# Leaky ReLU of the attention scores: the sum on TensorE, the positive part on ScalarE

## The chip, the cores and the metric

The program runs on one core of one Trainium2 chip. The metric is the device time of one execution, in microseconds (us). The kernel before took 1510.3 us, the median of three runs (1502.32 to 1512.88).

## The reference

The input is 128 graphs of 64 nodes with 256 features each, and a 0/1 adjacency matrix per graph. The features are normalised and pass three attention layers and a last map. One attention layer is

```
si = x @ attn_w[l, :d]
sj = x @ attn_w[l, d:]
scores = si[:, :, None] + sj[:, None, :] + attn_b[l]
scores = jnp.where(scores >= 0, scores, 0.2 * scores)
scores = jnp.where(mask, scores, -jnp.inf)
attn = jax.nn.softmax(scores, axis=-1)
agg = jnp.einsum('bij,bjd->bid', attn, x)
h = layernorm(x + agg, g1[l], beta1[l])
ff = jax.nn.gelu(h @ W1[l] + b1[l], approximate=False) @ W2[l] + b2[l]
x = layernorm(h + ff, g2[l], beta2[l])
```

The change touches the third and fourth of these lines, and the place where the mask comes in.

## The kernel before

**Tiling.** Two graphs fill the 128 partitions, and R = 4 such pairs make a group of 512 rows. There are 16 groups, each with L = 3 layers, so 48 units of work. A unit is one layer of one group. TEAM = 4 groups take turns: in turn j the four groups of a team run their first layer in four successive turns, then their second, then their third. A turn is one call of `body(B, j)`, and each engine has its own `body`. Twelve turns (TURN) are one round of a team.

**Stages in a turn.** In one turn the engines work on several units at once. `now` is the unit in its feed-forward part. `w` is the one after it, which gets its mix with the attention weights, its first layer norm and the transpose into `ht`. `s` is the next one, which gets its scores and its softmax. `v` is the unit before `now`, in its second layer norm. A turn is cut into C = 8 chunks (c = 0 to 7), the eight column blocks of the hidden layer. In each chunk TensorE does `first_product` (L885, six products 512 wide) and, three chunks later, `second_product` (L898, twelve products 256 wide). ScalarE does the Gelu (L564) and a half-precision copy (L568). VectorE does the low half `act_lo` (L832). Everything else is written by hand between the chunks, and this written order is the order of each engine's queue. An engine that waits holds up all that is written behind it.

**The scores before.** VectorE reduces the dot products s_i and s_j (L710, chunks 0 and 1). GpSimd puts s_j on a diagonal (`diag`, L472). TensorE multiplies it by a block matrix of ones (L963, chunk 2), so that `ps_s` has s_j spread over the rows of each graph. VectorE, in chunk 3 and behind the residual sum `y` (L745), adds s_i and the mask `off` in four instructions of 64 columns (L753), takes max(0.2 t, t) (L757), the row maximum (L760) and subtracts it (L762, `shifted`). Behind that come the statistics of `y` (L683) and the end of chunk 3: `act_lo` (L832), the aggregation (L690) and `var` (L692). ScalarE takes the exponential in chunk 4 (L597), which needs another table than the Gelu, so a table is loaded ahead of it and another behind it.

**ScalarE's order around the change.** In chunk 3: the first half of `h` (L551), Gelu and copy, the second half of `h` (L588). In chunk 4: Gelu and copy, the exponential. In chunk 5: Gelu and copy, then the layer norm of `y` (L602, four instructions). In chunk 6: the two copies into `ht` (L557), Gelu and copy. VectorE's low half of `ht` (L789) follows, and without both halves TensorE can't begin the next turn.

**GpSimd's order.** `diag` (L472), in four of twelve turns the sum `x_again` (L478, 1024 columns), the reciprocal root of the first layer norm (L451), the product `hb` (L490, 1024 columns) once both halves of `h` are there, the root for `y` (L451), the second `hb` (L496), and the four steps that end a unit's x (L513, L517).

**PSUM.** `ps_s` holds the scores and later in the same turn (chunk 5) one half of the transposes of `h`, so TensorE waits there until the scores were read.

Of the kernel before, what the change touches and what calls it, by code (L numbers as in the profile page):

```python
# [32 lines left out]
ALU = mybir.AluOpType  # L33
# [3 lines left out]
P = 128  # L37
N = 64
# [7 lines left out]
R = 4  # L46
# [50 lines left out]
def gnn_block(nc, x, adj, adjt_g, attn_w, attn_b, w1, b1, w2, b2, g1, g1_row, beta1, beta1_row, g2, beta2, wl, lab, out):  # L97
# [7 lines left out]
    with ctx:  # L105
# [52 lines left out]
        s_ij = sb("s_ij", [P, 2, 2, R])  # L158
        dots_junk = sb("dots_junk", [P, 2, D])
        diag = sb("diag", [P, R, N])  # L160
        score = sb("score", [P, R, N])
        leaky = sb("leaky", [P, R, N])
        row_max = sb("row_max", [P, R])
        shifted = sb("shifted", [P, R, N])
# [81 lines left out]

        dots_ready = sem("dots_ready")
        diag_ready = sem("diag_ready")
        spread = sem("spread")
        scored = sem("scored")  # L250
        leaked = sem("leaked")
        max_ready = sem("max_ready")
        shift_ready = sem("shift_ready")
# [168 lines left out]
        def _(pool):  # L422
# [32 lines left out]
            def body(B, j):  # L455
                a2, v, now, w, s, e = (Unit(B, j + i, U) for i in (-2, -1, 0, 1, 2, 3))
                if e.starts():
                    n = e.group()
                    pool.wait_ge(in_var, n * 2 + 2)

                    wait(pool, in_ready, (n - 1) * R)
                    scale_and_shift(LN_IN[e.j % 2], in_rstd, n * 2 + 1)
                if j == -1:

                    pool.wait_ge(rows_in, 16 * 5)
                    nc.gpsimd.tensor_tensor(c1_r[:, :, :], c1_r[:, :, :], b2_r[:, :, :], ALU.add).then_inc(c1_ready, 1)
                    pool.wait_ge(c1_ready, 1)
                if s.there():

                    pool.wait_ge(dots_ready, s.done(2 * R, 2 * R))  # L470
                    wait(pool, spread, s.done(1))
                    nc.gpsimd.tensor_tensor(diag[:, :, :], delta[:, :].unsqueeze(1).to_broadcast([P, R, N]),  # L472
                                            s_ij[:, s.j % 2, 1, :].unsqueeze(2).to_broadcast([P, R, N]), ALU.mult).then_inc(diag_ready, 1)
                if v.ends():

                    g = v.group()
                    pool.wait_ge(x_again_loaded, g * 16 + 16)
                    nc.gpsimd.tensor_tensor(x_again[:, :, :], x_again[:, :, :], rows_of(beta2_r, L - 1), ALU.add).then_inc(x_again_ready, 1)  # L478
                if a2.ends():
                    g = a2.group()  # L480
                    pool.wait_ge(last_var, g * 2 + 2)
                    scale_and_shift(LN_LAST, last_rstd, g * 2 + 1)
                if w.there():

                    pool.wait_ge(u_var, w.done(2, 2))
                    scale_and_shift(LN_U, u_rstd, w.done(2, 1))
                if w.there():
                    pool.wait_ge(h_ready, w.done(R, R))
                    wait(pool, y_ready, upto(v, 2))
                    nc.gpsimd.tensor_tensor(hb[w.j % 2][:, :, :], h[:, :, :], rows_of(g1_r, w.p), ALU.mult).then_inc(hg_ready, 1)  # L490
                if v.there():
                    pool.wait_ge(y_var, v.done(2, 2))
                    scale_and_shift(LN_Y, y_rstd, v.done(2, 1))
                if w.there():
                    pool.wait_ge(hg_ready, w.done(1, 1))
                    nc.gpsimd.tensor_tensor(hb[w.j % 2][:, :, :], hb[w.j % 2][:, :, :], rows_of(c1_r, w.p), ALU.add).then_inc(hb_ready, 1)  # L496
                if now.fixed and B == 0 and j == 1:

                    pool.wait_ge(rows_scaled, 2)
                if v.there():  # L500


                    if v.p < L - 1:
                        to, rest = xs[j % 3], rows_of(beta2_r, v.p)

                        wait(pool, u_ready, upto(now, R))
                    else:
                        to, rest = x2[v.j % 2], x_again[:, :, :]
                        wait(pool, result_ready, (v.group() - 1) * 2)
                    for i in range(2):  # L510
                        half_rows = slice(2 * i, 2 * i + 2)
                        pool.wait_ge(xn_ready, v.done(R, R // 2 * (i + 1)))
                        nc.gpsimd.tensor_tensor(to[:, half_rows, :], xn[:, half_rows, :], rows_of(g2_r, v.p, 2), ALU.mult).then_inc(xg_ready, 1)  # L513
                        pool.wait_ge(xg_ready, v.done(2, i + 1))
                        if v.p == L - 1 and i == 0:
                            pool.wait_ge(x_again_ready, v.group() + 1)
                        nc.gpsimd.tensor_tensor(to[:, half_rows, :], to[:, half_rows, :], rest[:, half_rows, :], ALU.add).then_inc(x_ready, 1)  # L517
# [4 lines left out]
        def _(act):  # L522
# [21 lines left out]
            def body(B, j):  # L544
                a3, a2, v, now, w, s, e = (Unit(B, j + i, U) for i in (-3, -2, -1, 0, 1, 2, 3))
                for c in range(C):
# [38 lines left out]
                    if c == 3 and w.there():  # L585

                        for r in HALVES[1]:
                            nc.scalar.activation(h[:, r, :], u[:, r, :], ACT.Identity, bias=shift[:, LN_U, r:r + 1],  # L588
                                                 scale=rstd[:, LN_U, r:r + 1]).then_inc(h_ready, 1)
                    if c == 4 and s.there():  # L590

                        act.wait_ge(shift_ready, s.done(1, 1))
# [42 lines left out]
        def _(dve):  # L635
# [59 lines left out]
            def body(B, j):  # L695
                a3, a2, v, now, w, s, e = (Unit(B, j + i, U) for i in (-3, -2, -1, 0, 1, 2, 3))
                for c in range(C):
# [41 lines left out]
                    if tail_step:  # L739
# [3 lines left out]
                        for i in range(2):  # L743
# [1 line left out]
                            nc.vector.scalar_tensor_tensor(out=y[:, 2 * i:2 * i + 2, :], in0=ps_f[i][:, :, :], scalar=1.0 / (SA * SW),  # L745
                                                           in1=hb[v.j % 2][:, 2 * i:2 * i + 2, :], op0=ALU.mult,
                                                           op1=ALU.add).then_inc(y_ready, 1)
                    if c == 3 and s.there():

                        dve.wait_ge(spread, s.done(1, 1))  # L750
                        dve.wait_ge(off_ready, s.group() + 1)
                        for r in range(R):
                            nc.vector.scalar_tensor_tensor(out=score[:, r, :], in0=ps_s[:, r * N:(r + 1) * N],  # L753
                                                           scalar=s_ij[:, s.j % 2, 0, r:r + 1], in1=off[s.j % TEAM][:, r, :],
                                                           op0=ALU.add, op1=ALU.add).then_inc(scored, 1)
                        dve.wait_ge(scored, s.done(R, R))
                        nc.vector.scalar_tensor_tensor(out=leaky[:, :, :], in0=score[:, :, :], scalar=SLOPE, in1=score[:, :, :],  # L757
                                                       op0=ALU.mult, op1=ALU.max).then_inc(leaked, 1)
                        dve.wait_ge(leaked, s.done(1, 1))
                        nc.vector.tensor_reduce(row_max[:, :], leaky[:, :, :], AX_X, ALU.max).then_inc(max_ready, 1)  # L760
                        dve.wait_ge(max_ready, s.done(1, 1))
# [108 lines left out]
        def _(pe):  # L870
# [43 lines left out]
            def body(B, j):  # L914
                a3, a2, v, now, w, s, e = (Unit(B, j + i, U) for i in (-3, -2, -1, 0, 1, 2, 3))
                for c in range(C):
# [23 lines left out]
                    if c == 1 and w.there():  # L940
# [12 lines left out]
                        for r in range(R):  # L953
                            mm = nc.tensor.matmul(ps_a[r // 2][:, r % 2, :], pt[:, r, :], xs[w.j % 3][:, r, :], start=True, stop=True)
                            if r % 2:
                                mm.then_inc(mixed, 1)
                    if c == 2 and s.there():

                        pe.wait_ge(diag_ready, s.done(1, 1))
                        wait(pe, ht_lo_ready, upto(now, K))  # L960
                        if a3.ends():
                            pe.wait_ge(rt_lo_ready, a3.group() * K + K)
                        nc.tensor.matmul(ps_s[:, 0:R * N], blocks[:, :], diag[:, :, :].rearrange("p r n -> p (r n)"),  # L963
                                         start=True, stop=True).then_inc(spread, 1)
                    if c in (3, 4) and a3.ends():
                        g = a3.group()

# [14 lines left out]
                    if c == 5 and w.there():  # L982

                        pe.wait_ge(h_ready, w.done(R, R))
                        wait(pe, scored, upto(s, R))
                        wait(pe, pt_ready, upto(w, 1))
                        if a3.ends():
                            pe.wait_ge(rt_lo_ready, a3.group() * K + K)
# [67 lines left out]
```

## Time and profile before

| | |
|---|---|
| median of three runs | 1510.3 us (1502.32 to 1512.88) |
| the profiled execution's own time | 1507.29 us |
| its span, from the first to the last instruction | 1505.5 us |
| TensorE matmul busy | 1338.5 us, 89% |
| VectorE busy | 1292.6 us, 86% |
| ScalarE busy | 1018.9 us, 68% |
| GpSimd busy | 780.5 us, 52% |
| mean granted TensorE clock | 0.984 |

Durations come from the one profiled execution. In the timeline a row gives the start in us from the span's start, the time in us, the engine, the line of the kernel, the operation, what it writes and reads, and in brackets the idle time of the engine ahead of it with the engine that ended it. Rows of equal instructions in a row are merged (x4). A busy time can contain waiting: an instruction that has started and can't get at the memory is shown as busy.

### The profile page before, as it was taken

How to read it: one execution, taken by the hardware profiler on the slowest of the kernel's cores; microseconds unless marked ns; L12 is line 12 of the kernel's file. 1: busy time of each engine (PE TensorE's matmuls, PEld its weight loads, DVE VectorE, ACT ScalarE, POOL GpSimd, SP SyncE). 2: the span in 40 equal slices, each digit the busy share in tenths (PEclk: the TensorE clock that was granted, in tenths of full speed). 3: DMA queues.
4: the chain of work that ended last, by engine and by line, in shares of the span. 5: the costliest groups of instructions: out<-in, count | busy, mean ns of one | idle time of the engine just before them, and what ended most of it. 6: DMA issues, size and time to landing. Idle time of an engine off the chain costs nothing.

```text
span 1505.5 us, 26811 instructions
## 1 busy us (share of the span) xinstructions
PE 1338.5 (89%) x8768; PEld 919.1 (61%) x8768; DVE 1292.6 (86%) x3560; ACT 1018.9 (68%) x1677; POOL 780.5 (52%) x627
## 2 busy tenths in 40 slices
PE   5898888887988999898988999899898899999996
PEld 4566666554655766665655666566565576666653
DVE  6788788789998888788999788787999987878865
ACT  3577767776765776767866567768776677676752
POOL 2444645665543554655655345547655456465643
PEclk9999999999999999999999999999999999999998
DMA  7100100011100100001110010001110000000011
GB/s 252 47 1 1 42 1 1 19 53 40 39 22 15 46 2 1 1 22 32 46 42 22 15 39 1 1 1 39 42 40 33 15 15 1 1 1 22 22 37 62
DMA packets 42331, 42.82 MB, mean 28 GB/s; under 512 B 10800, under 2 KB 38480, under 8 KB 42192
## 3 DMA queue, kind: packets, MB, share of 16 engines
q1 hardware_dynamic: 42192, 41.09, 8.8%
q8 instruction: 73, 1.20, 0.3%
q14 instruction: 66, 0.54, 0.1%
HBM read 32.69 MB, written 8.39 MB: 27 GB/s over the span
## 4 chain that ended last, share of the span: by engine, by line
DVE 41%; ACT 23%; issue 21%; PE 8%; POOL 5%; DMA 1%; DVEq 0%; ACTq 0%; SPq 0%; POOLq 0%
DVE act_lo L832 11%; DVE stats L683 6%; DVE dots_junk L710 5%; ACT y L602 4%; ACT act L564 4%; DVE u L733 3%; DVE stage L777 3%; ACT L564 3%; DVE ht L789 3%; ACT L597 3%; POOL rstd L451 3%; PE ps_h L885 2%; ACT u L588 2%; PE ps_f L898 2%; ACT expd L597 2%
## 5 line engine op out<-in xcount | busy, mean ns | idle before, releaser
L885 PE MATMUL ps_h<-ht,w_hi 128*128 128x512 f16 x1536 | 460.6, 382 | 50.0 <-DVE ht L789 44.0
L898 PE MATMUL ps_f<-w_hi,act_hi 128*128 128x256 f16 x1536 | 422.4, 275 | 42.1 <-DVE y L745 42.0
L564 ACT ACTIVATE act<-ps_h,b_f 128x512 f32<-128x512 f32 x384 | 260.6, 679 | 244.0 <-PE ps_h L885 243.0
L898 PE MATMUL ps_f<-w_lo,act_hi 128*128 128x256 f16 x1536 | 421.8, 275 | 0.0
L898 PE MATMUL ps_f<-w_hi,act_lo 128*128 128x256 f16 x1536 | 421.7, 275 | 0.0
L832 DVE SCALAR_TENSOR_TENSOR act_lo<-act,act_hi 128x512 f16<-128x512 f32 x384 | 330.3, 873 | 12.8 <-ACT act_hi L568 8.2
L885 PE MATMUL ps_h<-ht,w_lo 128*128 128x512 f16 x768 | 292.8, 381 | 0.0
L451 POOL TENSOR_TENSOR rstd<-var,half 128x4 f32<-128x4 f32 x128 | 153.8, 1202 | 259.6 <-DVE neg_mean L693 259.6
L568 ACT ACTIVATE act_hi<-act 128x512 f16<-128x512 f32 x384 | 242.0, 630 | 27.4
L885 PEld LDWEIGHTS ps_h<-ht,w_hi 128*128 128x128 f16 x1536 | 148.7, 98 | 159.4 <-ACT act L564 28.2
L490 POOL TENSOR_TENSOR hb<-u,g_r 128x1024 f32<-128x1024 f32 x48 | 130.7, 2722 | 165.7 <-ACT u L588 165.7
L898 PEld LDWEIGHTS ps_f<-w_hi,act_hi 128*128 128x128 f16 x1536 | 151.1, 98 | 99.7 <-issue 33.2
L898 PEld LDWEIGHTS ps_f<-w_lo,act_hi 128*128 128x128 f16 x1536 | 151.4, 99 | 40.7 <-issue 0.6
L898 PEld LDWEIGHTS ps_f<-w_hi,act_lo 128*128 128x128 f16 x1536 | 151.4, 99 | 18.6
L472 POOL TENSOR_TENSOR diag<-delta,s_ij 128x256 f32<-128x256 f32 x48 | 40.3, 839 | 195.1 <-DVE s_ij L710 192.4
L789 DVE SCALAR_TENSOR_TENSOR ht<-ps_s,ht 128x512 f16<-128x512 f32 x48 | 32.8, 682 | 126.1 <-ACT ht L557 126.1
L551 ACT ACTIVATE u<-u,shift,rstd 128x256 f32<-128x256 f32 x96 | 52.4, 593 | 126.4 <-POOL shift L453 126.4
L885 PEld LDWEIGHTS ps_h<-ht,w_lo 128*128 128x128 f16 x768 | 75.6, 98 | 91.9 <-issue 2.2
L496 POOL TENSOR_TENSOR hb<-hb,c_r 128x1024 f32<-128x1024 f32 x48 | 118.0, 2458 | 0.2
L710 DVE CUSTOM_DVE_ANT_0 dots_junk<-xs,attn_r,attn_b_r 128x256 f32<-128x256 f32 x192 | 105.5, 549 | 2.3 <-issue 2.3
L602 ACT ACTIVATE y<-y,shift,rstd 128x256 f32<-128x256 f32 x192 | 99.0, 586 | 10.0 <-POOL shift L453 10.0
L692 DVE TENSOR_SCALAR var<-mv 128x4 f32<-128x4 f32 x128 | 100.9, 788 | 4.4
(107 smaller groups left out, 2247.1 us busy)
## 6 DMA issues: line engine op xcount, KB each, us to landing
x_in<-in_x SPq DMA_DIRECT2D x16, 512.0 KB, 4.3
stage<-in_x SPq DMA_DIRECT2D x16, 512.0 KB, 4.0
out<-stage SPq DMA_DIRECT2D x32, 256.0 KB, 2.2
stage<-in_w SPq DMA_DIRECT2D x6, 1024.0 KB, 8.7
adjt_in<-in_adj_t SPq DMA_DIRECT2D x32, 128.0 KB, 2.7
adj_in<-in_adj SPq DMA_DIRECT2D x16, 128.0 KB, 3.9
attn_r<-in_attn_w SPq DMA_DIRECT2D x1, 768.0 KB, 5.1
stage<-in_wl SPq DMA_DIRECT2D x1, 512.0 KB, 4.0
```

Of the source, the lines that this page charges most:

```text
L451: nc.gpsimd.tensor_tensor(rstd[:, ln, :], var[:, ln, :], half[:, :], ALU.pow).then_inc(done, 1)
L490: nc.gpsimd.tensor_tensor(hb[w.j % 2][:, :, :], h[:, :, :], rows_of(g1_r, w.p), ALU.mult).then_inc(hg_ready, 1)
L496: nc.gpsimd.tensor_tensor(hb[w.j % 2][:, :, :], hb[w.j % 2][:, :, :], rows_of(c1_r, w.p), ALU.add).then_inc(hb_ready, 1)
L564: nc.scalar.activation(act32[:, c % RING, :], ps_h[c % 2][:, :], ACT.Gelu, bias=b1_f[:, now.p, c:c + 1], scale=1.0 / (SA * SW)).then_inc(a ...
L568: nc.scalar.activation(act_hi[:, c % RING, :], act32[:, c % RING, :], ACT.Copy, scale=SA).then_inc(act_hi_ready, 1)
L602: nc.scalar.activation(xn[:, r, :], y[:, r, :], ACT.Identity, bias=shift[:, LN_Y, r:r + 1], scale=rstd[:, LN_Y, r:r + 1]).then_inc(xn_read ...
L683: nc.vector.bn_stats(stats[:, ln, r, :], of[:, r, :]).then_inc(done, 1)
L692: nc.vector.tensor_scalar(var[:, ln, :], mv[:, ln, :, 1], eps, scale, ALU.add, ALU.mult).then_inc(var_done, 1)
L710: nc.vector.tensor_tensor_reduce(dots_junk[:, i, :], xs[s.j % 3][:, r, :], attn_r[:, s.p, i, :], 1.0 / SA, attn_b_r[:, s.p:s.p + 1] if i = ...
L832: nc.vector.scalar_tensor_tensor(out=act_lo[:, chunk % RING, :], in0=act32[:, chunk % RING, :], scalar=SA, in1=act_hi[:, chunk % RING, :], ...
L885: mm = nc.tensor.matmul(ps_h[c % 2][:, :], a[:, v.p, k, c * P:(c + 1) * P], ht[v.j % 2][:, b, k, :], start=(k == 0 and n == 0), stop=(k == ...
L898: mm = nc.tensor.matmul(ps_f[r // 2][:, r % 2, :], a[:, c % RING, r * P:(r + 1) * P], b[:, v.p, c, :], start=(c == 0 and r % 2 == 0 and n ...
```

## The change

The sum s_i + off is made by GpSimd in one new instruction (`si_off`) behind `diag`. TensorE's product with the block matrix moves from chunk 2 to chunk 3 and stays open, and a second product, with the identity matrix, adds `si_off` to it, so `ps_s` holds the whole score t. ScalarE, at the end of chunk 3, writes `positive` = relu(0.8 t). VectorE, now in chunk 4 instead of 3, writes `leaky` = 0.2 t + positive out of `ps_s`, and goes on with the row maximum and `shifted` as before. The four instructions of L753 and the old L757 are gone. The statistics of `y` and the end of chunk 3 now stand ahead of the scores on VectorE. The transposes of `h` wait for `leaky`.

```diff
@@ GpSimd, behind diag
+                    pool.wait_ge(off_ready, s.group() + 1)
+                    nc.gpsimd.tensor_tensor(si_off[:, :, :], off[s.j % TEAM][:, :, :],
+                                            s_ij[:, s.j % 2, 0, :].unsqueeze(2).to_broadcast([P, R, N]), ALU.add).then_inc(si_off_ready, 1)
@@ ScalarE, behind the second half of h (L588)
+                    if c == 3 and s.there():
+                        act.wait_ge(spread, s.done(1, 1))
+                        wait(act, leaked, s.done(1))
+                        nc.scalar.activation(positive[:, :, :].rearrange("p r n -> p (r n)"), ps_s[:, 0:R * N], ACT.Relu,
+                                             scale=1.0 - SLOPE).then_inc(positive_ready, 1)
@@ VectorE
-                    if c == 3 and s.there():
-                        dve.wait_ge(spread, s.done(1, 1))
-                        dve.wait_ge(off_ready, s.group() + 1)
-                        for r in range(R):
-                            nc.vector.scalar_tensor_tensor(out=score[:, r, :], in0=ps_s[:, r * N:(r + 1) * N],
-                                                           scalar=s_ij[:, s.j % 2, 0, r:r + 1], in1=off[s.j % TEAM][:, r, :],
-                                                           op0=ALU.add, op1=ALU.add).then_inc(scored, 1)
-                        dve.wait_ge(scored, s.done(R, R))
-                        nc.vector.scalar_tensor_tensor(out=leaky[:, :, :], in0=score[:, :, :], scalar=SLOPE, in1=score[:, :, :],
-                                                       op0=ALU.mult, op1=ALU.max).then_inc(leaked, 1)
+                    if c == 4 and s.there():
+                        dve.wait_ge(positive_ready, s.done(1, 1))
+                        nc.vector.scalar_tensor_tensor(out=leaky[:, :, :], in0=ps_s[:, 0:R * N].rearrange("p (r n) -> p r n", r=R), scalar=SLOPE,
+                                                       in1=positive[:, :, :], op0=ALU.mult, op1=ALU.add).then_inc(leaked, 1)
@@ TensorE
-                    if c == 2 and s.there():
+                    if c == 3 and s.there():
...
                         nc.tensor.matmul(ps_s[:, 0:R * N], blocks[:, :], diag[:, :, :].rearrange("p r n -> p (r n)"),
-                                         start=True, stop=True).then_inc(spread, 1)
+                                         start=True, stop=False)
+                        pe.wait_ge(si_off_ready, s.done(1, 1))
+                        nc.tensor.matmul(ps_s[:, 0:R * N], ident[:, :], si_off[:, :, :].rearrange("p r n -> p (r n)"),
+                                         start=False, stop=True).then_inc(spread, 1)
...
-                        wait(pe, scored, upto(s, R))
+                        wait(pe, leaked, upto(s, 1))
```

## Rows read from the trace of the kernel before

**Rows 1.** The page's first part: busy time, share of the span, instructions.

```profile
PE 1338.5 (89%) x8768; PEld 919.1 (61%) x8768; DVE 1292.6 (86%) x3560; ACT 1018.9 (68%) x1677; POOL 780.5 (52%) x627
```

**Rows 2.** Waits: who waited for whom: total us, times, longest us.

```profile
DVE ht L789 <- ACT ht L557: 126.1, 34, 4.0
```

**Rows 3.** Timeline of ScalarE in one turn, around 905 to 917 us.

```profile
905.11 1.09 ACT L551 ACTIVATE u<-u,shift,rstd 128x256 f32<-128x256 f32 x2 [2.73 <-POOL shift L453]
...
907.42 1.07 ACT L588 ACTIVATE u<-u,shift,rstd 128x256 f32<-128x256 f32 x2
908.40 0.67 ACT L564 ACTIVATE act<-ps_h,b_f 128x512 f32<-128x512 f32 x1
...
909.84 1.28 ACT L597 ACT_TABLE_LOAD   x1
...
916.78 0.57 ACT L557 ACTIVATE ht<-ps_s 128x512 f16<-128x512 f32 x1
```

**Rows 4.** Timeline of VectorE in the same turn.

```profile
904.84 0.85 DVE L753 SCALAR_TENSOR_TENSOR score<-ps_s,s_ij,off 128x64 f32<-128x64 f32 x4
905.73 0.43 DVE L757 SCALAR_TENSOR_TENSOR leaky<-score 128x256 f32<-128x256 f32 x1
906.19 0.42 DVE L760 TENSOR_REDUCE row_max<-leaky 128x4 f32<-128x256 f32 x1
906.64 0.43 DVE L762 TENSOR_TENSOR shifted<-leaky,row_max 128x256 f32<-128x256 f32 x1
...
917.39 0.69 DVE L789 SCALAR_TENSOR_TENSOR ht<-ps_s,ht 128x512 f16<-128x512 f32 x1 [3.96 <-ACT ht L557]
```

**Rows 5.** Timeline of GpSimd in the same turn.

```profile
903.78 1.02 POOL L451 TENSOR_TENSOR rstd<-var,half 128x4 f32<-128x4 f32 x1 [3.90 <-DVE neg_mean L693]
...
908.58 2.75 POOL L490 TENSOR_TENSOR hb<-u,g_r 128x1024 f32<-128x1024 f32 x1 [3.50 <-ACT u L588]
```

**Rows 6.** Timeline of VectorE and of GpSimd near 46 us.

```profile
46.69 1.14 DVE L796 TENSOR_TENSOR adj_f<-adj_in,delta 128x256 f32<-128x256 int32 x1
...
45.19 2.35 POOL L490 TENSOR_TENSOR hb<-u,g_r 128x1024 f32<-128x1024 f32 x1 [2.19 <-ACT u L588]
```

**Rows 7.** One line's instructions (L796, L789, L472): duration ns min/median/max, first and last start.

```profile
L796 DVE TENSOR_TENSOR adj_f<-adj_in,delta x16: 411/418/1135, 17.1 to 1148.4; 128x256 f32<-128x256 int32 x16
L789 DVE SCALAR_TENSOR_TENSOR ht<-ps_t,ht x48: 673/680/682, 51.5 to 1434.0; 128x512 f16<-128x512 f32 x48
L472 POOL TENSOR_TENSOR diag<-delta,s_ij x48: 612/920/1003, 22.9 to 1387.9; 128x256 f32<-128x256 f32 x48
```

**Rows 8.** Groups by line and shape, ScalarE: busy us, mean ns, idle before.

```profile
L597 ACT ACTIVATE expd<-shifted,ln_sp 64x256 f32<-64x256 f32 x96 | 48.5, 506 | 5.4 <-DVE shifted L762 3.6
L578 ACT ACTIVATE pt<-ps_t 128x512 f32<-128x512 f32 x48 | 27.8, 578 | 4.3 <-PE ps_t L931 4.3
```

**Rows 9.** Timeline of ScalarE near 55 us.

```profile
55.06 1.28 ACT L564 ACT_TABLE_LOAD   x1 [6.05 <-PE ps_h L885]
```

**Rows 10.** Timeline of TensorE: a spread, and the wait in chunk 3.

```profile
736.29 0.59 PE L963 MATMUL ps_s<-diag,blocks 128*128 128x256 f32 x2
736.72 0.27 PE L898 MATMUL ps_f<-w_hi,act_hi 128*128 128x256 f16 x1
...
904.39 0.28 PE L898 MATMUL ps_f<-w_hi,act_hi 128*128 128x256 f16 x1 [0.43 <-DVE y L745]
```

**Rows 11.** Timeline of VectorE and GpSimd in turns where VectorE doesn't idle.

```profile
733.53 2.35 POOL L478 TENSOR_TENSOR stage<-stage,beta_r 128x1024 f32<-128x1024 f32 x1
...
735.23 1.20 DVE L832 SCALAR_TENSOR_TENSOR act_lo<-act,act_hi 128x512 f16<-128x512 f32 x1
...
825.91 5.30 DVE L777 TENSOR_SCALAR stage<-adjt_h,labels 128x512 f16<-128x512 f16 x4
```

**Rows 12.** Timeline of TensorE; then stretches: length, busy PE, PEld, DVE, ACT, POOL, PEclk, DMA share, GB/s.

```profile
709.04 0.40 PE L898 MATMUL ps_f<-w_hi,act_hi 128*128 128x256 f16 x1 [4.02 <-DVE y L745]
...
706.00:713.00 7.00, 3.96 (x16) 2.40 (x17) 6.83 (x24) 4.62 (x10) 1.21 (x2) 0.61 0.01 4
```

More of the change, by code:

```diff
@@ L160, in gnn_block @@
         diag = sb("diag", [P, R, N])
-        score = sb("score", [P, R, N])
+        si_off = sb("si_off", [P, R, N])
+        positive = sb("positive", [P, R, N])
         leaky = sb("leaky", [P, R, N])
@@ L248, in gnn_block @@
         diag_ready = sem("diag_ready")
+        si_off_ready = sem("si_off_ready")
+        positive_ready = sem("positive_ready")
         spread = sem("spread")
-        scored = sem("scored")
         leaked = sem("leaked")
```

## The prediction

> **What bounds the kernel now.** I read the busy shares first [rows 1]. TensorE and VectorE look like the bound, ScalarE looks free. That is an average over two kinds of turn, so I read the waits next. VectorE waited for ScalarE's copies into `ht` 34 times, 126.1 us in all [rows 2]. So in 34 of the 48 turns VectorE arrives early at L789 and stands idle, 3.96 us in the turn shown [rows 4]. I then read the timelines of such a turn. ScalarE runs with no gap worth naming from the first half of `h` at 905.11 to `ht` at 916.78 [rows 3]. From there VectorE leads (L789, `act_lo`, the dot products, the mix, the first layer norm), then GpSimd's root, and the turn closes. The score instructions lie in VectorE's idle part of the turn and ScalarE's work lies on the chain. In the other turns, some 13, those with the last map, the one-hot matrices or the loads of a new team, VectorE is the bound.
>
> **What the change removes.** On VectorE four additions, from 904.84 to 905.73, so 0.89 us a turn [rows 4]. The new `leaky` reads PSUM and one tile in SBUF; I take it at the 0.46 us step of the old one (906.19 less 905.73). Over 48 turns VectorE loses 43 us of work. In the 34 turns that buys nothing, since it only adds to the 3.96 us of idle.
>
> **What ScalarE gains.** One Relu over 128x256 from PSUM, in the chain. Nearest row: the exponential of as many columns, 506 ns [rows 8]; L588's end (908.49) lies 0.09 behind the next start [rows 3], so the step is 0.41 us. Bounds: the copy of twice the width from PSUM takes 578 ns, so not more than a step of 0.49; from below I allow 0.3, as half the columns must be cheaper than 0.49. The Relu needs the table that is there: L610 and L618 use it between Gelus. By the Trainium skill, ScalarE: Activation LUTs, section "What ACT_TABLE_LOAD costs", an ACTIVATE with one pointer operand takes about 280 ns and 0.833 ns per column, here 493 ns; the sum would change by under 1 us.
>
> **The new wait, and what stands behind it.** This is the larger term. `shifted` was ready at 907.07 and the table load ahead of the exponential began at 909.84 [rows 3, 4]: 2.8 us of slack. Now VectorE waits for `positive`. It starts at 908.40, ends near 908.9. `leaky`, `row_max` and `shifted` follow at about 908.96, 909.42 and 909.88. But the end of L588 at 908.49 also releases GpSimd's `hb` product, which starts at 908.58 [rows 5]. So `shifted` now begins inside it. What happens to a `tensor_tensor` with both inputs in SBUF that starts inside this very instruction is in the trace: L796, of the same size, takes 411 to 418 ns elsewhere and 1.14 us at 46.69, ending at 47.83, 0.29 behind L490's end at 47.54 [rows 6, 7]. `leaky` and `row_max` aren't held: forms with one input from PSUM, as L789, stay within 673 to 682 ns in all 48 turns, with GpSimd's L513 and L517 beside it [rows 7]. L490 takes 2.35 us where VectorE leaves it alone [rows 6], so it ends at 910.93 and `shifted` at 911.22. The table load doesn't start ahead of the wait: at 55.06 it comes behind 6.05 us of waiting for TensorE [rows 9]. So the exponential's load begins at about 911.28 instead of 909.84. That is 1.44 us; the Relu's own 0.41 lies inside it. In the early and late turns the same reckoning gives 1.50. I take 1.45 us, and since ScalarE is without gaps down to `ht`, and L602, L513, L517 hang on it too, the turn grows by all of it: 34 x 1.45 = **+49 us**.
>
> **TensorE.** The spread takes 0.43 us (736.29 to 736.72), and the second product as much [rows 10]. Chunk 2 loses 0.43, chunk 3 gets 0.86. Ahead of the second product of chunk 3 TensorE waits 0.43 us for `y` anyway, 0.6 from the last issue [rows 10]. Nothing on the path; 20.6 us of busy time. Should that cover go, 0.43 x 48 = 21 us is its price. `ps_s` is needed back by the transposes in chunk 5; `leaky` is done at 909.4, the transposes come at about 910.2: no wait.
>
> **GpSimd.** `si_off` is another instruction of `diag`'s size, 0.61 to 1.00 us [rows 7]. In the 34 turns it lies in the 3.90 us of idle behind `diag` [rows 5] and costs nothing. In 16 turns L478 stands behind it, and VectorE's `act_lo` runs into L478 (1.20 us instead of 0.69) [rows 11]. L478 shifts by 0.57, and `act_lo` with it: 16 x 0.5 = **+8 us**.
>
> **The turns that VectorE bounds.** It loses 0.89 us of work, but the wait for `positive` and then for L490 gives most of that back. Laid out on the four kinds of such a turn: at 708 us nothing (-0.1), since a Gelu waits for TensorE there; at 741 us -0.2, since `act_lo` was behind L490 before too; at 778 us -0.9, where ScalarE's later `ht` becomes the limit; at 813 us about -2.3. There four one-hot instructions take 5.30 us at 825.91 because they meet GpSimd's L513 and L517 one after another [rows 11]; with those 1.45 us later they pass ahead of them in about 1.1 us, and the dot products then wait for x. Three of each kind: -3.5 x 3 = **-10 us**. Such meetings can as well turn out worse, so I allow -25 to +12.
>
> **Sum.** 1505.5 + 49 + 8 - 10 = 1552.5 us of span, and 1.8 us around it (1507.29 less 1505.5) give 1554 us. The profiled execution lies 3 us under the median of the runs, well inside their spread; I say **1554 us**.
>
> **Rivals.**
> *Only the Relu counts* (12%): `shifted` isn't held by L490. It would then end at 910.30, the load begin at 910.36, 0.52 us late: 34 x 0.52 = 18, with 8 and some -6: 1527 us. Against it stands L796 [rows 6].
> *Faster, VectorE's work is the bound* (6%): each turn gets shorter by the 0.89 us, 48 x 0.89 = 43 us: 1464 us. It decides if ScalarE had slack of 1.4 us between 905 and 917, that is if `ht` were waited for by nobody. The 34 waits speak against it [rows 2], the 86% for it [rows 1]. The Trainium skill, Perfetto Trace Analysis, section "Optimizing Scalar/DVE Operations", says that moving work to ScalarE may make sense where VectorE is saturated, and this would be that case.
> *No change* (7%): the meetings in the VectorE-bound turns, and others that I can't see, give back far more than 10 us: 1500 to 1520 us.
> *TensorE's clock* (5%): the wait for `ht` grows by up to 1.45 us. A gap of 4.02 us ahead of 709.04 was followed by a granted clock of 0.61 over 706 to 713, that is a stretch at 1.2 GHz [rows 12]. Were it so in each of the 34 turns, the 6.2 us of TensorE work from the turn's start to the mix, with 1 us to spare, would double: over 5 us a turn, 1700 us and more. The waits of TensorE for `ht` before left no such mark: the clock's mean over the span is 0.984.
> The forecast itself gets 70%.
>
> **The numbers.** The main case with the bounds of its terms (1.3 to 1.6 us a turn, GpSimd 0 to 16, the VectorE-bound turns -25 to +12) spans about 1528 to 1585. The range reaches down to 1520 to take in the Relu-only case, and up to 1588. About 1% is what a measurement of this kernel tells from no change, here 1495 to 1525. Faster by more: 7%. Within: 11%, the no-change case and the lower half of the Relu-only one. Slower: 82%.
>
> **What would show it.** `shifted` with a mean near 1.7 us instead of 0.42, ending 0.29 behind L490; L490 at 2.35. The exponential's table load idle ahead of it by about 1 us, waiting for `shifted`. The period of the light turns 28.3 instead of 26.8 us. VectorE's busy time down by less than 43 us, since `shifted` gives back. Idle at `leaky`, waiting for `positive`. No wait of TensorE for `si_off`. I am wrong if `shifted` stays at 0.42 us, or if VectorE's waits for `ht` (126.1 us) shrink instead of growing.

## The result and the profile after

The changed kernel takes 1525.1 us, the median of four runs (1523.94 to 1525.62), against 1509.2 us for the kernel before in the same series. The ratio is 1.011, with a 95% interval of 1.0089 to 1.0131: 1.1% slower. The profiled execution took 1523.94 us, its span is 1522.1 us, 16.6 us above the span before. The forecast was 1554 us: the direction came, a third of the amount.

The page of the kernel after, its busy times:

```profile
PE 1364.6 (90%) x8864; PEld 940.9 (62%) x8864; DVE 1254.1 (82%) x3368; ACT 1032.5 (68%) x1725; POOL 779.1 (51%) x675
```

VectorE has 38.5 us less to do than in [rows 1], TensorE 26 more. The waits of the kernel after (who waited for whom: total us, times, longest us):

```profile
DVE ht L794 <- ACT ht L562: 124.5, 33, 4.3
DVE leaky L762 <- ACT positive L599: 61.6, 48, 4.8
```

In total the wait for `ht` is what it was [rows 2]: it grew from 3.96 to 4.29 us in a light turn (one of the 34 in which VectorE idles most) and shrank by 1.5 to 1.7 us in each of six others. VectorE's saved time turned into a new wait, for `positive`, in every turn. The 38.5 us are also not the four additions alone. In the kernel before, GpSimd's `hb` product held VectorE's small instruction `var` (1.92 us at 909.43, ending 0.02 us behind `hb`); in the kernel after it holds `shifted` instead. The group of `var` before and after:

```profile
L692 DVE TENSOR_SCALAR var<-mv 128x4 f32<-128x4 f32 x128 | 100.9, 788 | 4.4
```

```profile
L703 DVE TENSOR_SCALAR var<-mv 128x4 f32<-128x4 f32 x128 | 23.8, 186 | 4.4
```

Other groups of the kernel after (busy us, mean ns, idle before):

```profile
L767 DVE TENSOR_TENSOR shifted<-leaky,row_max 128x256 f32<-128x256 f32 x48 | 71.3, 1485 | 1.6
...
L477 POOL TENSOR_TENSOR si_off<-off,s_ij 128x256 f32<-128x256 f32 x48 | 29.2, 609 | 0.0
...
L599 ACT ACTIVATE positive<-ps_s 128x256 f32<-128x256 f32 x48 | 17.3, 361 | 2.2 <-PE ps_s L971 2.2
```

`shifted` takes 1485 ns where it took 0.43 us [rows 4]. It is held, as forecast. Now the timelines of the turn that answers to [rows 3 to 5]: ScalarE, then VectorE, then GpSimd (start us, us, engine, line):

```profile
917.25 1.08 ACT L593 ACTIVATE u<-u,shift,rstd 128x256 f32<-128x256 f32 x2
918.23 0.36 ACT L599 ACTIVATE positive<-ps_s 128x256 f32<-128x256 f32 x1
918.50 0.68 ACT L569 ACTIVATE act<-ps_h,b_f 128x512 f32<-128x512 f32 x1
919.28 0.63 ACT L573 ACTIVATE act_hi<-act 128x512 f16<-128x512 f32 x1
919.93 1.28 ACT L608 ACT_TABLE_LOAD   x1
921.22 1.04 ACT L608 ACTIVATE expd<-shifted,ln_sp 64x256 f32<-64x256 f32 x2
...
919.54 1.51 DVE L767 TENSOR_TENSOR shifted<-leaky,row_max 128x256 f32<-128x256 f32 x1
...
918.40 2.37 POOL L495 TENSOR_TENSOR hb<-u,g_r 128x1024 f32<-128x1024 f32 x1 [3.50 <-ACT u L593]
```

`shifted` ends at 921.05, 0.28 behind `hb`'s end at 920.77. But the table load began at 919.93, 1.12 us ahead of that end. It ran during the wait, and the exponential follows it with no gap, 0.17 us after `shifted`. What the turn lost is the Relu's step, 918.50 less 918.23 = 0.27 us: light turns went from 26.84 to 27.12 us and from 27.75 to 28.02. The cover is almost used up: in nearly all light turns the exponential starts 0.09 to 0.18 us after the end of `shifted`, and in e1, where ScalarE does wait for it, 0.10 us lie between that end and ScalarE's next start.

**Where the 16.6 us are**, turn by turn. A turn is taken here from the start of one unit's `u` on VectorE to the start of the next unit's, and it is named by its place among the twelve of a team (0 to 11). Most light turns are those of places 3 to 9. Places 3 to 9 (28 light turns): +8.2 us, of which 28 x 0.27 = 7.6. Place 10 (4 turns): +4.9, four Relus and `si_off` ahead of `x_again`, with 1.75 in the last. Places 11, 0, 1 and 2 (15 turns): +5.1, of which 1.9 in the last turn of place 2. The last stretch gives 1.8 back. These are single profiled executions, and the kernel before alone ran in 1502.32 to 1512.88 us. The light turns agree within 0.04 us between two such executions, the one-hot turns (places 11, 0, 1 and 2) don't: see e2.

### The profile page after: what moved, and what is told of

The parts are those of the page before. It is cut to its first block, busy times and chain, and to the rows that moved or that the text cites. A ratio compares the mean times of both kernels' runs of the same rounds, so it can differ in the third digit from the quotient of the medians.

```text
span 1522.1 us, 26916 instructions
## 1 busy us (share of the span) xinstructions
PE 1364.6 (90%) x8864; PEld 940.9 (62%) x8864; DVE 1254.1 (82%) x3368; ACT 1032.5 (68%) x1725; POOL 779.1 (51%) x675
## 4 chain that ended last, share of the span: by engine, by line
DVE 33%; ACT 23%; issue 18%; PE 16%; POOL 7%; DMA 1%; ACTq 0%; DVEq 0%; SPq 0%; POOLq 0%
DVE act_lo L837 9%; PE ps_f L903 5%; PE ps_h L890 5%; DVE dots_junk L721 5%; ACT act L569 4%; ACT y L613 4%; DVE stage L782 4%; DVE stats L694 4%; POOL rstd L453 3%; ACT u L593 3%; ACT L569 3%; DVE ht L794 3%; ACT L608 3%; DVE u L744 2%; ACT expd L608 2%
## 5 line engine op out<-in xcount | busy, mean ns | idle before, releaser
L837 DVE SCALAR_TENSOR_TENSOR act_lo<-act,act_hi 128x512 f16<-128x512 f32 x384 | 346.8, 916 | 11.7 <-ACT act_hi L573 7.1
L453 POOL TENSOR_TENSOR rstd<-var,half 128x4 f32<-128x4 f32 x128 | 145.6, 1137 | 227.9 <-DVE neg_mean L704 227.9
L890 PEld LDWEIGHTS ps_h<-ht,w_hi 128*128 128x128 f16 x1536 | 148.3, 99 | 165.2 <-ACT act L569 31.4
L903 PEld LDWEIGHTS ps_f<-w_hi,act_hi 128*128 128x128 f16 x1536 | 151.7, 99 | 99.5 <-issue 31.4
L495 POOL TENSOR_TENSOR hb<-u,g_r 128x1024 f32<-128x1024 f32 x48 | 113.2, 2357 | 165.6 <-ACT u L593 165.6
L794 DVE SCALAR_TENSOR_TENSOR ht<-ps_s,ht 128x512 f16<-128x512 f32 x48 | 32.7, 682 | 124.5 <-ACT ht L562 124.5
L501 POOL TENSOR_TENSOR hb<-hb,c_r 128x1024 f32<-128x1024 f32 x48 | 114.4, 2383 | 0.2
L518 POOL TENSOR_TENSOR xs<-y,g_r 128x512 f32<-128x512 f32 x64 | 89.6, 1401 | 45.7 <-ACT y L613 45.7
```

The lines of the kernel that those rows point to most:

```text
L453: nc.gpsimd.tensor_tensor(rstd[:, ln, :], var[:, ln, :], half[:, :], ALU.pow).then_inc(done, 1)
L794: nc.vector.scalar_tensor_tensor(out=ht[w.j % 2][:, 1, k, :], in0=ps_k[k][:, :], scalar=SA, in1=ht[w.j % 2][:, 0, k, :], op0=ALU.mult, op1 ...
L837: nc.vector.scalar_tensor_tensor(out=act_lo[:, chunk % RING, :], in0=act32[:, chunk % RING, :], scalar=SA, in1=act_hi[:, chunk % RING, :], ...
L890: mm = nc.tensor.matmul(ps_h[c % 2][:, :], a[:, v.p, k, c * P:(c + 1) * P], ht[v.j % 2][:, b, k, :], start=(k == 0 and n == 0), stop=(k == ...
L903: mm = nc.tensor.matmul(ps_f[r // 2][:, r % 2, :], a[:, c % RING, r * P:(r + 1) * P], b[:, v.p, c, :], start=(c == 0 and r % 2 == 0 and n ...
```

## The experiments

Each ratio below is to the kernel before, timed in the same series, with its 95% interval.

Theory A, after this reading: the load runs ahead of the wait, so the blocked `shifted` costs nothing in a light turn. Rival: the load waits, and something else gave the time back.

**e1: the exponential's wait for `shifted` ahead of the load.** In the kernel after, the load went ahead of the wait that is written first, which stays with the ACTIVATE. The same three waits in another order:

```diff
-                        act.wait_ge(shift_ready, s.done(1, 1))
                         wait(act, p_turned, s.done(1))
                         wait(act, sum_ready, s.done(1))
+                        act.wait_ge(shift_ready, s.done(1, 1))
```

> The changed kernel with one thing changed: on ScalarE the three waits of the exponential are written in another order, shifted last. In the trace of the changed kernel only the first written wait (that for shifted) sits on the exponential itself, behind the table load. Theory L (the load runs while shifted is late, and hides it): now the wait stands ahead of the load, the load starts at the end of shifted, some 1.2 us later in each of the 34 turns that ScalarE bounds, and the time is 1525 + 34 x 1.2 - some 7 = about 1559 us, near the 1554 that was predicted. Rival W (the load waited all along, and shifted is late by only 0.3 us): no change, 1525 us.

Measured: 1544.6 us, ratio 1.023 [1.0213, 1.0247]. ScalarE in a light turn of this kernel:

```profile
928.36 1.28 ACT L608 ACT_TABLE_LOAD   x1 [1.23 <-DVE shifted L767]
929.65 1.04 ACT L608 ACTIVATE expd<-shifted,ln_sp 64x256 f32<-64x256 f32 x2
```

The load now idles 1.23 us for `shifted`. Light turns take 28.35 and 29.27 us, 1.5 us above the kernel before: this is the 1.45 us of the prediction. So that wait was priced right, and it doesn't happen in the kernel as written. But the whole grew by 19.6 us only, where about 34 were expected, since turns of place 2 fell from 36.9 to 30.0 us.

**e2: the same order in the kernel before.**

> The kernel before with the same new order of the exponential's three waits. There shifted is ready 2.8 us ahead of the load. Both theories: the same time as the kernel before within 3 us; if it is slower, the new order has a price of its own that has to come off e1.

Measured: 1507.7 us, ratio 0.9995 [0.9983, 1.0006]. The order itself costs nothing where `shifted` is early. Its profiled execution (1503.1 us) also shows what single turns are worth as evidence: light turns are within 0.03 us of the kernel before, but the first turn of place 11 took 33.93 us instead of 36.38, the last of place 2 took 35.25 instead of 33.61, and turn 0 19.18 instead of 21.66. So the 1.9 us that the kernel after has in that last turn of place 2 aren't shown to be of the change.

**e3: the Relu's work twice.** A second Relu of that size, from `si_off` into a spare tile, behind the first.

```diff
+                        nc.scalar.activation(again[:, :, :].rearrange("p r n -> p (r n)"), si_off[:, :, :].rearrange("p r n -> p (r n)"), ACT.Relu,
+                                             scale=1.0 - SLOPE)
```

> The changed kernel with a second Relu of the same size on ScalarE (out of si_off, into a tile that nobody reads) right behind the first. Theory L (what is left of the growth is the Relu's own step on ScalarE's chain): again 0.27 to 0.36 us in each of the 34 turns, +9 to +12 us, 1535 us; the row of shifted stays as it is. Rival W (the growth is the late shifted): the second Relu comes behind the signal for VectorE and hides in ScalarE's wait, 1525 us.

Measured: 1538.4 us, ratio 1.0188 [1.0156, 1.022]. Light turns +0.32 us each, so work on ScalarE counts in full there, some 10 us. The rest of the profiled execution's growth is mainly two turns of place 11 that went from 33.4 to 37.4 and 37.5 us, less 3 in a third; no run isolates what moved them.

**e4: `si_off` written behind `x_again` on GpSimd.**

> The changed kernel with GpSimd's new sum si_off written behind x_again instead of ahead of it. If the term of the prediction holds (x_again is pushed back by 0.57 us in 16 turns, and act_lo runs into it), about 8 us come back: 1517 us. Rival: TensorE then waits for si_off in those turns, or another meeting takes its place: 1525 us or more.

Measured: 1523.8 us, ratio 1.0088 [1.0071, 1.0105], so the 8 us didn't come back. Two turns of place 10 fell from 31.5 to 30.9 us, the 0.57 us of the prediction; the four together gave 1.6 us. Then two of place 11 rose from 33.4 to 37.1 and 37.4. Again place 11, but the profiled execution is the slowest of the four (1530.1 us; the others took 1522.5 to 1524.4), so this need not be so in the others.

**e5: the whole score path one chunk earlier.** TensorE's two products in chunk 2, the Relu at the end of ScalarE's chunk 2, VectorE's part in chunk 3.

```diff
@@ TensorE, both products; ScalarE, the Relu
-                    if c == 3 and s.there():
+                    if c == 2 and s.there():
@@ VectorE: leaky, row_max, shifted
-                    if c == 4 and s.there():
+                    if c == 3 and s.there():
```

> The same parts as the changed kernel in other places: TensorE's two products in chunk 2, ScalarE's Relu at the end of chunk 2 (ScalarE idles 2.8 us there in a light turn, waiting for the first layer norm), VectorE's part in chunk 3 where it was before. Theory L: the Relu leaves ScalarE's chain and shifted comes ahead of GpSimd's hb product, so the 34 turns lose their 0.27 us (-9 us) and VectorE keeps its saved 0.89 us in the 13 turns that it bounds, less what the meetings with GpSimd take: 1525 - 9 - 5 = about 1511 us, and shifted at 0.42 us. Rival (TensorE's second product is what costs): chunk 2 now carries both, 0.43 us more in each turn, 1525 us or more.

Measured: 1503.8 us, ratio 0.9998 [0.9988, 1.0008]. Its groups, and ScalarE in a light turn:

```profile
L767 DVE TENSOR_TENSOR shifted<-leaky,row_max 128x256 f32<-128x256 f32 x48 | 20.4, 425 | 1.6
...
893.35 0.36 ACT L613 ACTIVATE positive<-ps_s 128x256 f32<-128x256 f32 x1
...
896.19 1.09 ACT L556 ACTIVATE u<-u,shift,rstd 128x256 f32<-128x256 f32 x2 [2.48 <-POOL shift L455]
```

The Relu now lies in ScalarE's idle time ahead of `h`, and `shifted` ahead of `hb`. Light turns are back at 26.85 and 27.75 us: there VectorE's four additions are gone and nothing is gained. The kernel as a whole is no faster than before. In its profiled execution (1500.0 us) that is a balance: two turns of place 2 took 32.34 us instead of 36.8, and those of place 10 took some 4 us more in all.

**e6: e5 with `si_off` behind `x_again`.**

> e5 with si_off behind x_again on GpSimd as in e4. Theory: the gains add up, another 8 us: about 1503 us, under the kernel before. Rival: TensorE's chunk 2 comes one chunk earlier than in e4, and now waits for si_off behind x_again (2.35 us) in 16 turns: +1 us or more in each, 1525 us or more.

Measured: 1510.4 us, ratio 1.003 [1.0018, 1.0042]: slower than e5, with the three turns of place 11 at 36.0 to 36.7 us. The mechanism of the rival is there, below its size: TensorE waits for `si_off` ten times, 16.4 us in all, up to 2.0 us in the first three turns of place 10 and 3.2 us in the fourth.

**The switch.** In the turns of places 11, 0, 1 and 2 VectorE makes eight one-hot matrices (L782 after), the second four ahead of `row_sum` and of `ht`'s low half. In the kernels before and after and in e1 to e6, where the exponential starts 13.1 us or more after `u`, the low half of `ht` stood at 19.3 to 20.3 us in places 11 and 2; where it starts at 11.6 to 12.5, it stood at 21.4 to 23.5. One turn is an exception, the first of place 11 in e2 (13.1 and 21.4). ScalarE's `xn`, two steps behind the exponential, releases GpSimd's last chain (L518, L522), and this, I supposed, decides who is first.

**e7: the late order of e1 in the turns with one-hots alone.**

```diff
+                        if not a2.ends():
                             act.wait_ge(shift_ready, s.done(1, 1))
                         wait(act, p_turned, s.done(1))
                         wait(act, sum_ready, s.done(1))
+                        if a2.ends():
+                            act.wait_ge(shift_ready, s.done(1, 1))
```

> The kernel after, with the exponential's wait for `shifted` put ahead of the table load only in the twelve turns with one-hot matrices; the other turns keep the order of the kernel after. Theory 1 (the load ran during the wait, and which way the one-hots and GpSimd's last x chain pass each other hangs on when the exponential starts, 13.1 us after u or 12.1): the light turns stay at 27.12 and 28.02 us, the turns of place 2 fall from 36.9 to 30.0 as in the first experiment, turn 11 from 36.2 to 33.2; in all about -21.5 us: span 1500, time 1502, at or under the kernel before. Rival A (what shortened place 2 in the first experiment was a state carried in from the later light turns, such as the phase of the transfers or the clock): place 2 stays near 36.9 and the time at 1525 or, with 1.3 us for each of twelve turns, 1540. Rival B (nothing hangs on the start of the exponential, differences between runs): within 3 us of 1525.

Measured: 1500.65 us, ratio 0.9969 [0.9957, 0.998]; span 1498.4, that is 23.7 under the kernel after. Light turns 27.13 as there, place 2 at 30.04, 30.04 and 29.83, turn 11 at 33.20: each as forecast. A table load held back in twelve turns, so that the exponential starts 0.1 to 1.3 us later there (1.3 in the turns of place 2), made the kernel faster by 1.4% (0.9969 against 1.011). One turn of place 2, in the kernel after (VectorE, GpSimd, TensorE, and a stretch of 8 us with its busy PE, PEld, DVE, ACT, POOL, then PEclk, the granted TensorE clock as a share of 2.4 GHz, DMA share, GB/s):

```profile
835.22 5.31 DVE L782 TENSOR_SCALAR stage<-adjt_h,labels 128x512 f16<-128x512 f16 x4
...
834.83 1.60 POOL L518 TENSOR_TENSOR xs<-y,g_r 128x512 f32<-128x512 f32 x1 [1.14 <-ACT y L613]
836.50 1.26 POOL L522 TENSOR_TENSOR xs<-xs,beta_r 128x512 f32<-128x512 f32 x1
837.73 1.31 POOL L518 TENSOR_TENSOR xs<-y,g_r 128x512 f32<-128x512 f32 x1
839.12 1.26 POOL L522 TENSOR_TENSOR xs<-xs,beta_r 128x512 f32<-128x512 f32 x1
...
840.58 3.61 PE L1008 MATMUL ps_a<-stage,pick 128*48 128x512 f16 x8 [4.18 <-DVE stage L782]
...
836.00:844.00 8.00, 3.82 (x10) 1.13 (x8) 7.97 (x11) 3.10 (x6) 4.22 (x4) 0.71 0.08 26
```

and the same turn in e7:

```profile
824.97 1.13 DVE L785 TENSOR_SCALAR stage<-adjt_h,labels 128x512 f16<-128x512 f16 x4
...
825.87 1.36 POOL L518 TENSOR_TENSOR xs<-y,g_r 128x512 f32<-128x512 f32 x1 [2.44 <-ACT y L616]
...
826.15 1.91 PE L1011 MATMUL ps_a<-stage,pick 128*48 128x512 f16 x8
...
823.00:831.00 8.00, 8.00 (x51) 4.75 (x50) 7.58 (x15) 7.21 (x14) 5.41 (x5) 1.00 0.20 66
```

In the kernel after each of the four one-hots meets one of GpSimd's four instructions and takes 1.35 or 1.42 us instead of 0.34; TensorE waits 4.18 us for the last, the granted clock of the stretch is 0.71, part of it at 1.2 GHz, and the eight products take 3.61 us. In e7 the one-hots are through before L518 starts (1.13 us for four), and TensorE never stops. By the Trainium skill, SBUF — State Buffer, section "Who interferes with whom", a `tensor_scalar` in a 2-port mode and a GpSimd instruction exclude each other for the whole of the one that has the port pair. The one-hots' ends, each 0.15 us behind an end of L518 or L522, agree; that these `tensor_scalar` instructions run in such a mode is not shown by a run here.

**e8, e9, e10: the second four one-hots written behind `ht`'s low half**, in the kernel after, in the kernel before and in e5.

```diff
-                    if c in (5, 6) and a2.ends():
+                    if c == 5 and a2.ends():
...
@@ behind the low half of ht
+                    if c == 6 and a2.ends():
+                        for l in range(LABELS // 4, LABELS // 2):
+                            one = nc.vector.tensor_scalar(onehot[:, l, :], adjt_h[:, :], labels[:, l:l + 1], None, ALU.is_equal)
+                        one.then_inc(onehot_ready, 1)
```

> The kernel after, with VectorE's second four one-hot matrices written behind the low half of `ht` instead of ahead of it. Theory 1 (the 23.2 to 23.4 us at which `ht`'s low half comes in the turns of place 2 and in turn 11 are four one-hots that each meet GpSimd): `ht`'s low half at about 18 to 19.7 us after u in all turns with one-hots, turns of place 2 near 30 to 32, and the whole 15 to 25 us under the kernel after: 1500 to 1510. Against the next kernel, which has the same move in the kernel before, the difference is then the plain sum of the light turns (34 x 0.27 = 9), of x_again (16 x 0.5 = 8) and of what VectorE saves (0 to -10): +7 to +17. Rival (the one-hots cost what they cost wherever they stand): the same time as the kernel after, within 4 us, as the next stretch of VectorE gets longer by what `ht` gains.

> Control: the kernel before with the same move of the one-hots. Theory 1: turn 11 (36.4 us) and the three of place 2 (36.8, 36.8, 33.6) get 3 to 6 us shorter, the others stay: 1488 to 1500. Rival (one-hots cost the same wherever they stand): 1505 to 1512.

> The kernel with TensorE's two products in chunk 2, the Relu at the end of ScalarE's chunk 2 and VectorE's part in chunk 3, and with the one-hots moved as in the two kernels before it. Theory 1: light turns as before (26.85 and 27.75), turns of place 11 about 32 to 33, of place 2 about 30 to 32: 1488 to 1500, at or a little under the control, since VectorE has 0.9 us less to do in its twelve bound turns. Rival (x_again behind `si_off` and the new order of the others give that back): 1500 to 1510, as the same kernel without the move of the one-hots (1503.8).

Measured: e8 1537.9 us, ratio 1.0221 [1.0202, 1.0239]; e9 1520.9, 1.0103 [1.0086, 1.012]; e10 1523.4, 1.0117 [1.01, 1.0134]. All three were forecast to gain and lost 13 to 20 us against the same kernel without the move; my theory of the turn was wrong here, and the rival of an unchanged time as well. `ht`'s low half did come at 18.4 us instead of 23.4 in place 2, and the turn didn't get shorter. TensorE in e8:

```profile
845.89 2.78 PE L1012 MATMUL ps_a<-stage,pick 128*48 128x512 f16 x8 [4.43 <-DVE stage L799]
```

TensorE's count product stands at the head of chunk 7, ahead of the last second product and all of the next turn. Its wait for the one-hots is the bound. In this turn of place 2 it is 4.43 us instead of 4.18, and the loss is elsewhere: in two turns of place 11, where it is 4.75 and 4.79 us instead of 0.3 and the turn takes 37.6 us instead of 33.4, and in the last stretch (+4.1 us).

**e11 to e14: the count product moved to chunk 0 of the next turn**, behind the first product: alone in the kernel after (e11), with late one-hots in the kernel after (e12), in the kernel before (e13) and in e5 (e14).

```diff
@@ TensorE
-                    if c == 7 and a2.ends():
-                        g = a2.group()
...
-                            mm = nc.tensor.matmul(ps_counts[now.there()], pick[:, l, :], onehot[:, l, :],
@@ TensorE, behind the transposes of expd
+                    if c == 0 and a3.ends():
+                        g = a3.group()
...
+                            mm = nc.tensor.matmul(ps_counts[v.there()], pick[:, l, :], onehot[:, l, :],
```

> The kernel after, with TensorE's eight products that count by the one-hot matrices (L1008) moved from the head of chunk 7 to chunk 0 of the next turn, behind the first product. Theory 2 (what the one-hots cost is TensorE's wait of 4.2 us for them at the head of chunk 7, with all its work of the next turn queued behind it): the last 12 products of the feed-forward run at 18.6 us after u, and the next turn starts with `ht`'s low half at 24.7 instead of 28.65; less 1.9 us for the count, which now lies on the way to the mix: turns of place 2 from 36.9 to 33 to 35, in all -6 to -14: 1511 to 1519. Rival (VectorE's own queue sets the turn): within 3 us of 1525.

> Both moves in the kernel after: the one-hots behind `ht`'s low half, the count in the next turn. Theory 2: TensorE starts the next turn at 19.7 us after u instead of 27.8 (one-hots alone) or 28.65 (the kernel after): turns of place 2 at 30 to 31, turns of place 11 from 37.6 to about 32 to 34, others as they are; 1494 to 1508. Rival (VectorE's own queue sets the turn): 1530 to 1538, as with the one-hots alone (1537.9).

> Control: both moves in the kernel before. The turns with one-hots no longer hang on who meets whom, so the kernel with both moves and the change should stand above this one by the plain sum: 34 light turns x 0.27 = 9, and x_again in 16 turns x 0.5 = 8, less at most 10 that VectorE saves in its twelve bound turns: +7 to +17 us. This one itself: 1482 to 1495. Rival (the change gains in bound turns as soon as the meetings are out of the way): difference under 3 us.

> Both moves, in the kernel with TensorE's products in chunk 2, the Relu at the end of ScalarE's chunk 2 and VectorE's part in chunk 3. Light turns as before (26.85 and 27.75). If VectorE's 0.9 us a turn are worth anything, it is here, in the twelve turns that it bounds: 0 to 10 us under the control, less 3 to 5 us for x_again behind `si_off`: 1478 to 1495. Rival (the same as the control plus x_again, nothing from VectorE): control +3 to +6.

Measured: e11 1529.8 us, ratio 1.0144 [1.0113, 1.0174]; e12 1511.2, 1.0012 [1.0, 1.0024]; e13 1492.2, 0.9886 [0.986, 0.9912]; e14 1497.3, 0.993 [0.9904, 0.9956]. TensorE in e11 and in e12, same turn:

```profile
840.58 1.03 PE L890 MATMUL ps_h<-ht,w_hi 128*128 128x512 f16 x2 [5.07 <-DVE ht L794]
```

```profile
833.10 0.60 PE L894 MATMUL ps_h<-ht,w_hi 128*128 128x512 f16 x2
...
836.15 1.91 PE L950 MATMUL ps_a<-stage,pick 128*48 128x512 f16 x8 [1.16 <-DVE stage L799]
```

With the count alone moved, TensorE waits for `ht` instead, which the one-hots still hold up, and behind 5.07 us of idle its first two products take 1.03 us, against 0.60 in e12: e11 missed its forecast of 1511 to 1519. With both moved this turn takes 31.4 us (e8: 36.1). So the turns of place 2 hang on TensorE's queue: both things that it waits for have to be early. e12 came 3 us above its forecast of 1494 to 1508, as turns of place 11 took up to 35.5 us. e13, the kernel **before** with both moves, is the fastest of all, 1.1% under it; the change isn't in it. e14 came 2 us above its forecast, where its rival had it: 3 to 6 us above e13.

**What the change is worth where fewer meetings decide.** e12 stands 19.0 us above e13 by the medians (span 1511.3 against 1490.0), a little more than the +7 to +17 forecast: places 3 to 9 +8.3, place 10 +5.4, place 11 +2.4, the last stretch +2.5, place 2 +1.5, place 0 +1.5, place 1 -0.1. e14 stands 5.1 above e13: light turns of places 4 to 9 nothing, place 3 +1.2 and place 10 +3.6 (`x_again` behind `si_off`), place 11 +1.0, the last stretch +1.0, place 1 -1.9. Three turns of place 1 are 1.0, 1.0 and 0.4 us shorter than in e13: the only ones in which VectorE's 0.9 us show. In the kernel after the same three are 0.76, 0.76 and 0.18 us shorter than in the kernel before.

## Why the prediction was right or wrong, point by point

**ScalarE bounds the light turns, VectorE's saving buys nothing there.** Right: e3 shows the full step of added ScalarE work, and e5 shows VectorE's work gone in light turns of the same length. The sign that I had named, a growing wait for `ht`, came in light turns only (3.96 to 4.29 us); the total went from 126.1 to 124.5, as the freed time became the wait for `positive`.

**The Relu's step, 0.41 us.** Too high: 361 ns, a step of 0.27, just under the lower bound of 0.3. I took it by the exponential, whose 506 ns [rows 8] are of an instruction with a tile for its bias; the Relu has none. In e3 the second Relu, also without one but read from SBUF as the exponential is, took 406 ns: so 45 ns of the difference go with the source, and 100 with the bias or the function, which no run separates. By the Trainium skill, ScalarE: Activation LUTs, section "What ACT_TABLE_LOAD costs", an ACTIVATE with immediate scale and bias takes 186 ns and 0.833 ns per column, which gives an estimate of 399 here. The measured 361 lies below that too, and nearer to it than to the 493 that I gave, which is the form with one pointer.

**`shifted` is held by `hb` until 0.29 us behind its end.** Right, in 47 of 48 turns (1485 ns mean, 0.28 behind). I hadn't seen that the same product held `var` before. The `hb` product kept its 2.35 us (2.36 mean).

**The table load doesn't start ahead of the wait.** Wrong, and this is the step that failed: the term of +49 us (1.45 us in each of 34 turns) measured 0.27 us a turn, 34 x 0.27 = +9. I had one row for it, a Gelu's load behind a wait for TensorE [rows 9], and that Gelu waits for two things: its bias `b1`, written first, and TensorE's product, written behind it. e1 shows that the load is placed behind the waits that are written later and ahead of the one written first, which stays with the ACTIVATE. In the kernel as it stands that first one is `shifted`. I saw [rows 9] and didn't ask which of its two waits had held the load. With the order turned the 1.45 us appeared, at 1.5. That nothing at all was lost beyond the Relu is partly luck: `shifted` came only just inside the load's 1.28 us.

**TensorE, nothing.** Right: 26.1 us more busy time (20.6 was forecast), no wait for `si_off` beyond 0.3 us in all.

**GpSimd, +8 us.** The mechanism is there, e4 gives 0.57 us back in two turns of place 10. Its size was about half: some 4 us in place 10 beyond the Relus, of which e4 gave 1.6 back, and little that can be told apart in the other places. What the rest of the 4 us is stays open.

**The VectorE-bound turns, -10 us.** Wrong, they came to +5.1, and wrong in the main term. The -0.9 us of place 1 (the turn at 778 us) came as -0.76, -0.76 and -0.18. I had -2.3 us in place 2 from one-hots passing ahead of GpSimd's chain, on the ground of a chain 1.45 us later. It was 0.26 us later, and the meeting stayed: 36.94 and 36.96 us against 36.77 and 36.76. The third came 1.9 us longer (see e2 for what that is worth). The mechanism itself is real, and I undersized it: in e1 it gave 6.7, 6.7 and 3.8 us against the kernel before, since TensorE waits for these matrices with the next turn behind it, and then runs at a lower granted clock. I had read one-hots and `x` alone. In e1 both terms show, against the kernel before: +42.9 us in places 3 to 9, -15.3 in place 2. In the kernel after, the two large terms were both wrong, and in opposite ways, so part of the error is hidden in the total.

**The rival that only the Relu counts.** Its 1527 us lie next to the measured 1525, but by luck. Its condition, a `shifted` that isn't held, didn't come (1485 ns), and its 0.52 us a turn were 0.27; the turns that VectorE bounds, taken there at -6, made up the rest with +5.1.

**The clock rival.** It didn't happen in light turns: the granted clock was 1.00 from 882.0 to 936.3 us of the kernel after, two whole light turns. In the turns of place 2 such a gap was there before the change already, here in the kernel before:

```profile
831.27 3.61 PE L1000 MATMUL ps_a<-stage,pick 128*48 128x512 f16 x8 [3.86 <-DVE stage L777]
```

## What to carry to other kernels

Read in the timeline which wait stands ahead of a table load before pricing a late input: put the wait that ends last first, so that the load hides in it (a light turn of 27.12 us against 28.35 in e1). Moving work off an engine that idles behind another paid nothing in the light turns here, at a busy share of 86%. Where two engines shut each other out, a start moved by 1.3 us on a third engine changed a turn by 6.9 us (e7). Take such meetings out of the written order first (e13), then judge a change on that base (e12 against e13).

## What I hadn't expected of the hardware

Each of four instructions of VectorE was held by another one of GpSimd: four `TENSOR_SCALAR` f16 one-hots took 5.31 us against 1.13 in e7. A `TENSOR_SCALAR` of four columns (`var`) was held too, 1.92 us instead of 0.17. The automatic table load ran inside a wait of the ACTIVATE it belongs to, 1.12 of its 1.28 us. An ACTIVATE of 256 columns from PSUM with no bias tile took 361 ns, a like one from SBUF 406 (e3).
